# Two attention stages on one chip: key slots stored by halves, with 64-row products paired on TensorE

### What does this kernel compute?

```
# attention inside the feed-forward block: 16 heads of 8, float32
scores = q @ k.T / sqrt(8);  w = softmax(scores);  ctx = w @ v;  out1 = layernorm(x + ctx @ Wo + bo)
router = softmax(out1 @ Wr); top 2 of 8 experts; acc += gate * (gelu(out1 @ We1[e] + be1[e]) @ We2[e] + be2[e])
# the attention block: 1x3 convolution, projection, q, k and v in bfloat16, 16 heads of 8
attn = softmax(q @ k.T / sqrt(8));  o = attn @ v;  out = o @ out_w.T
```

### What was edited?

Key slots are laid out by halves of the keys: rows 0 to 63 of a head's slot hold its parts for keys 0 to 511, rows 64 to 127 the same parts for keys 512 to 1023, and the query slot holds the head's query twice, once in each half of the rows. There are no zero rows left. Each product of scores now runs over 64 rows. In a step, one bank takes two heads from the lower rows and the other bank the other two heads from the upper rows (the values are picked to match, key_tile). TensorE's order in a step becomes: scores of side 0, second half of the peak begun in the step before, the turn and any further peak, the sums of the step before (one step later than they were), scores of side 1, first half of the next peak. TWO_PEAKS goes from 8 steps to 3, so that the last peak comes in step 50 rather than 45. The probabilities of the float32 attention get four buffers rather than two, and the sums of groups 1 and 3 another bank. Products whose results nothing reads are added beside the steps of the second attention (kept_busy: one more round of four in each step, three from step 52), and the peaks of the start are computed twice or three times over; the spare products behind the last expert are taken out. The gathering and the norm of the first attention move to later steps, the router's last part, the turning of the gates and the gated bias behind the steps. The maxima's DMA, the loads of the second attention's slots and those of the parts write both halves of the rows (four DMAs for each head rather than two).

```diff
...
@@ -47,25 +47,26 @@
 N_PRODUCTS = 6
 MROW = N_PRODUCTS * HD
 VW = 32
-THREE_BANKS = 2 * 49
-UP_AT = (52, 54, 57, 60)
+THREE_BANKS = 2 * 55
+UP_AT = (59, 60, 61, 62)
 EPS0, EPS1 = 1e-5, 1e-6
 
 PRODUCTS = ((0, 0), (0, 1), (0, 2), (1, 0), (1, 1), (2, 0))
 
 FIRST_SLOTS = 3
-SLOTS = [("k", 0, 0), ("q", 0, 0), ("k", 1, 0), ("k", 0, 1), ("k", 1, 1),
-         ("q", 0, 1), ("k", 0, 2), ("k", 1, 2), ("k", 0, 3), ("k", 1, 3)]
-SLOTS_OF = [3, 10]
-FIRST_PAIRS = 5
+SLOTS = [("q", 0), ("k", 0), ("k", 1), ("q", 1), ("k", 2), ("k", 3), ("q", 2), ("k", 4), ("k", 5), ("q", 3), ("k", 6), ("k", 7)]
 FILLED = PAIRS // 2
+BY_PE = 2 * FILLED
+HALF = P // 2
 
 
 AHEAD = 11
-FILLS = (1, 1, 0, 1, 0, 1, 1, 2, 0, 0, 0, 0)
+FILLS = (1, 1, 0, 1, 0, 1, 0, 1, 1, 1, 1, 1)
 CONV_AT = {2: ("keys", 0), 4: ("keys", 1), 7: ("values", 0), 9: ("values", 1), 10: ("queries", 0)}
-TWO_PEAKS = (0, 1, 3, 7, 12, 17, 22, 27)
+TWO_PEAKS = (0, 1, 3)
 TURN_AFTER, TURN_BEFORE = 3, 4
+KEEP_AFTER = 2
+NO_PEAKS = 52
 HEAD_SCALE = (1.0 / math.sqrt(HD), 1.0 / 2.828125)
 
 TABLES = dict(exp=6, gelu=10, silu=18, sqrt=3)
@@ -141,7 +142,7 @@
                     g = n // (2 * GH)
                     due[min(t + TURN_AFTER, KT * g - TURN_BEFORE)] = "turn", g
                 n += 1
-        steps.append(items + ([due[t]] if t in due else []))
+        steps.append(([due[t]] if t in due else []) + items)
     return start, steps
 
...
@@ -356,15 +357,31 @@
         def pick(j):
             return cst[:, CST["pick"] + j:CST["pick"] + j + 1]
 
-        def own_slot(h):
-
-            return h % 2 * PAIRS + h // 2
+        def rows_of(half):
+
+            return slice(HALF * half, HALF * (half + 1))
+
+        def pair_of(s, side):
+
+            return s // BT ^ side
+
+        def key_tile(s, pair):
+
+            return BT * pair_of(s, pair) + s % BT
 
         def peak_of(n):
 
             g, m = divmod(n, 2 * GH)
-            pair, par, qt = m // 4, m // 2 % 2, m % 2
-            return g, g // GROUPS, par * GH + 2 * pair + qt, GH * (g % GROUPS) + 2 * pair + par, qt
+            return g, g // GROUPS, m, GH * (g % GROUPS) + m // 2, m % 2
+
+        def slots_before(n):
+
+            h = n // 2
+            return SLOTS.index(("k", h)) + 1 if n != 1 else FIRST_SLOTS
+
+        def sums_bank(g):
+
+            return ps[:, 6 if g in (1, 3) else 7, 0:OWN]
 
         def score_bank(n):
...
@@ -376,7 +393,7 @@
 
         def probs_of(a, step, at, width):
             if a == 0:
-                return qk2[:, step % 2, at:at + width]
+                return (qk2, qk)[step % 4 // 2][:, step % 2, at:at + width]
             return flat(qk2).bitcast(BF16)[:, step % 4 * GH * OWN + at:step % 4 * GH * OWN + at + width]
 
...
@@ -758,10 +775,8 @@
                 v.tensor_tensor(acc, o1_tok, ps[:, 6, OWN:2 * OWN], ALU.add).then_inc(S["acc_ready"], 1)
                 dve.wait_ge(S["acc_ready"], 1)
 
-            beside = {36: (lambda: heads_out(0),), 45: (expert_norm,), 47: (expert_normed,), 49: (keep_out1,),
-                      51: (route_start,), 53: (route_probs, lambda: route_best(3, 4)),
-                      54: (lambda: route_best(5, 6), route_difference), 56: (route_gates,), 58: (keep_gates,),
-                      60: (expert_bias,)}
+            beside = {49: (lambda: heads_out(0),), 52: (expert_norm,), 53: (expert_normed,), 55: (keep_out1,), 56: (route_start,),
+                      57: (route_probs, lambda: route_best(3, 4), lambda: route_best(5, 6), route_difference)}
 
...
@@ -781,7 +796,10 @@
 
 
             dve.wait_ge(S["av_steps"], KT * ALL_G)
-            v.tensor_copy(o_st[:, (ALL_G - 1) % GROUPS, :], ps[:, 7, 0:OWN]).then_inc(S["o_kept"], 1)
+            v.tensor_copy(o_st[:, (ALL_G - 1) % GROUPS, :], sums_bank(ALL_G - 1)).then_inc(S["o_kept"], 1)
+            route_gates()
+            keep_gates()
+            expert_bias()
             for e in range(EXP - 1):
                 if e == 1:
                     heads_out(1)
...
 
                 for i in range(first, end):
-                    kind, s, u = SLOTS[i]
+                    kind, n = SLOTS[i]
                     if i >= 2:
                         pe.wait_ge(S["slots_kept"], i - 1)
                     bank = slot_bank(i)
                     if kind == "k":
                         pe.wait_ge(landed["sel_k"], 16)
-                        pe.wait_ge(S["k_parts_kept"], s + 1)
+                        pe.wait_ge(S["k_parts_kept"], 2)
                         for part in range(PARTS):
-                            at = (part * FILLED + u) * P
-                            ins = mm(ps[:, bank, :], sel_k[:, at:at + P], k_parts[:, part, blk(s)], start=part == 0,
-                                     stop=part == PARTS - 1)
+                            at = (part * FILLED + n // 2) * P + n % 2 * HALF
+                            for side in range(2):
+                                ins = mm(ps[HALF * side:HALF * (side + 1), bank, :], sel_k[:, at:at + HALF],
+                                         k_parts[:, part, blk(side)], start=part == 0, stop=part == PARTS - 1)
                     else:
                         pe.wait_ge(landed["sel_q"], 16)
                         pe.wait_ge(S["q_parts_kept"], 1)
                         for m in range(2):
                             for part in range(PARTS):
-                                at = (part * FILLED + 2 * u + m) * P
-                                ins = mm(ps[:, bank, m * OWN:(m + 1) * OWN], sel_q[:, at:at + P], q_parts[:, part, :],
-                                         start=part == 0, stop=part == PARTS - 1)
+                                at = (part * FILLED + n) * P + m * HALF
+                                for side in range(2):
+                                    ins = mm(ps[HALF * side:HALF * (side + 1), bank, m * OWN:(m + 1) * OWN],
+                                             sel_q[:, at:at + HALF], q_parts[:, part, :], start=part == 0, stop=part == PARTS - 1)
...
@@ -1113,57 +1133,75 @@
                     pe.wait_ge(S["ring_free"], at - 1)
                 return 2 * (at % 2)
 
-            def peak_scores(n):
-
-                g, a, _, h, qt = peak_of(n)
-                if n % (2 * GH) == 0:
+            def kept_busy(a, step, s):
+
+                return 0 if a == 0 or s == 0 else 1 if step < NO_PEAKS else 3
+
+            def peak_start(n):
+
+                g, a, m, h, _ = peak_of(n)
+                if a == 0 and h < BY_PE:
+                    pe.wait_ge(S["slots_kept"], slots_before(n))
+                elif m == 0:
                     if a:
-                        pe.wait_ge(slots_loaded[g % GROUPS], 16 * 2 * GH)
-                    elif g < len(SLOTS_OF):
-                        pe.wait_ge(S["slots_kept"], SLOTS_OF[g])
+                        pe.wait_ge(slots_loaded[g % GROUPS], 16 * 4 * GH)
                     else:
                         pe.wait_ge(p_loaded, 16 * 4)
-                if n == GH:
-                    pe.wait_ge(S["slots_kept"], FIRST_PAIRS)
-                bank = ring_bank()
-                for f in range(2):
-                    ins = mm(ps[:, bank + f, :], qslot[a][:, own_slot(h), tile(qt)],
-                             kslot[a][:, h // 2, blk(f)], start=True, stop=True)
+                return ring_bank()
+
+            def peak_half(n, bank, half):
+
+                _, a, _, h, qt = peak_of(n)
+                rows = rows_of(half)
+                return mm(ps[:, bank + half, :], qslot[a][rows, h, tile(qt)], kslot[a][rows, h, :], start=True, stop=True)
+
+            def peak_scores(n, times):
+
+                bank = peak_start(n)
+                for half in [0, 1] * times:
+                    ins = peak_half(n, bank, half)
...
                     S["ring_full"], 1)
 
-            def key_scores(g, s, par):
-
-                a, n = g // GROUPS, 2 * (KT * g + s) + par
-                if s == par == 0:
+            def key_scores(g, s, side):
+
+                a, n = g // GROUPS, 2 * (KT * g + s) + side
+                if s == side == 0:
                     pe.wait_ge(m_loaded[g % 2], 32 * (g // 2 + 1))
                 if n >= 2:
                     pe.wait_ge(S["probs_done"], n - 1 if n < THREE_BANKS else n - 2)
                 if n == THREE_BANKS:
                     pe.wait_ge(S["ring_free"], ring.n)
-                for pair in range(GH // 2):
-                    h = GH * (g % GROUPS) + 2 * pair + par
-                    ins = mm(ps[:, score_bank(n), pair * OWN:(pair + 1) * OWN], kslot[a][:, h // 2, tile(s)],
-                             qslot[a][:, own_slot(h), :], start=True, stop=True)
+                rows = rows_of(side)
+                for m in range(GH // 2):
+                    h = GH * (g % GROUPS) + 2 * pair_of(s, side) + m
+                    ins = mm(ps[:, score_bank(n), m * OWN:(m + 1) * OWN], kslot[a][rows, h, tile(s % BT)],
+                             qslot[a][rows, h, :], start=True, stop=True)
```

(177 more changed lines are left out.)

### What did one profiled run look like?

The page is one execution under the profiler, slowest core; times in us unless marked ns, Lnnn a source line. Parts: engine busy times, 40 slices in busy tenths (PEclk is TensorE's granted clock), DMA queues, the critical chain, the costliest instruction groups (busy, mean ns, idle before and its releaser), DMA issues.

```text
span 299.7 us, 4767 instructions; the slowest of 8 cores (298.8 to 299.7 us)
## 1 busy us (share of the span) xinstructions
PE 283.4 (95%) x1752; PEld 160.9 (54%) x1752; DVE 192.4 (64%) x360; ACT 190.7 (64%) x353; POOL 57.7 (19%) x96
## 2 busy tenths in 40 slices
PE   7999999989999999899879999999999899989998
PEld 2455554537455556597635534343344444459994
DVE  3967994989605302336997798887889983514215
ACT  2489875776625537516476376676779699985442
POOL 0093060030003504101041838110110110000000
DMA  6993301000001000000126651029100000000000
GB/s 136 329 291 28 121 1 52 0 0 2 0 0 45 10 0 0 3 0 0 31 78 125 149 167 52 9 25 273 20 1 4 2 1 1 2 0 2 0 3 18
DMA packets 13495, 14.85 MB, mean 50 GB/s; under 512 B 5400, under 2 KB 10016, under 8 KB 13088
## 3 DMA queue, kind: packets, MB, share of 16 engines
q1 hardware_dynamic: 13472, 14.55, 18.6%
HBM read 13.06 MB, written 1.44 MB: 48 GB/s over the span
## 4 chain that ended last, share of the span: by engine, by line
PE 66%; DVE 18%; ACT 11%; issue 3%; DMA 1%; POOL 0%; ACTq 0%; DVEq 0%; POOLq 0%
PE ps L842 12%; DVE neg_m L672 8%; PE ps L1130 7%; PE ps L1152 6%; ACT qk L1581 6%; PE ps L1165 6%; PE ps L1227 5%; PE ps L832 5%; PE ps L1285 5%; PE ps L855 5%; PE ps L983 3%; PE ps L961 3%; PE ps L918 2%; PE ps L973 1%; DMA big<-in_L_attn_x 1%
## 5 line engine op out<-in xcount | busy, mean ns | idle before, releaser
L1581 ACT ACTIVATE qk<-ps 128x512 f32<-128x512 f32 (+1 forms) x128 | 73.5, 600 | 20.3 <-PE ps L1152 19.6
L672 DVE TENSOR_REDUCE neg_m<-ps 128x1 f32<-128x1024 f32 x64 | 76.0, 1221 | 11.0 <-PE ps L1130 10.6
L842 PE MATMUL ps<-we,wf 128*128 128x512 f32 x128 | 57.1, 594 | 0.0
L842 PEld LDWEIGHTS ps<-we,wf 128*128 128x128 f32 x128 | 23.5, 190 | 25.3 <-issue 24.9
L1329 ACT ACT_TABLE_LOAD x23 | 29.5, 1283 | 1.1 <-PEq L1917 0.7
L1152 PE MATMUL ps<-qslot,kslot 128*128 128x256 bf16 x128 | 24.4, 275 | 0.0
L1152 PE MATMUL ps<-qk,kslot 128*128 128x256 bf16 x128 | 23.0, 275 | 0.4
L1152 PEld LDWEIGHTS ps<-qslot,kslot 128*128 128x128 bf16 x128 | 10.1, 97 | 20.0 <-ACT qk L1581 9.9
L1130 PE MATMUL ps<-kslot,qslot 128*128 128x512 bf16 x64 | 19.1, 380 | 1.6 <-ACT kslot L1521 0.9
L1165 PE MATMUL ps<-qk,wf 128*32 128x256 f32 x256 | 20.5, 391 | 0.0
L1617 ACT ACTIVATE qk<-ps,cols 128x256 f32<-128x256 f32 x32 | 12.8, 473 | 11.8 <-PE ps L1227 11.7
(11 more groups left out here) (242 smaller groups left out, 451.2 us busy)
## 6 DMA issues: line engine op xcount, KB each, us to landing
we<-in_L_ffn_We SPq DMA_DIRECT2D x2, 1024.0 KB, 7.1
wf<-in_wf SPq DMA_DIRECT2D x1, 1280.0 KB, 17.5
rot<-in_rot SPq DMA_DIRECT2D x1, 1024.0 KB, 12.2
wf<-in_wf SPq DMA_DIRECT2D x1, 1024.0 KB, 14.9
w<-in_w SPq DMA_DIRECT2D x1, 960.0 KB, 9.6
kp_dram<-big SPq DMA_DIRECT2D x12, 64.0 KB
kslot<-kp_dram SPq DMA_DIRECT2D x2, 384.0 KB, 5.7
w<-in_w SPq DMA_DIRECT2D x1, 580.0 KB, 19.1
```

Source lines behind the costliest of these rows:

```text
L672: v.tensor_reduce(neg_m[:, g % 2, at:at + 1], pair, AX.X, ALU.max, negate=True).then_inc(S["ring_free"], 1)
L842: ins = mm(ps[:, bank, :], wf[:, at:at + P], src[:, blk(fc)], start=fc == 0, stop=fc == FC - 1)
L1581: fn(probs_of(a, step, par * 2 * OWN, 2 * OWN), ps[:, score_bank(n), :], ACT.Exp, scale=HEAD_SCALE[a]).then_inc(S["probs_done"], 1)
```

### How long did it take before?

| | |
|---|---|
| time, median of 3 runs | 301.57 us (301.35 to 302.03) |
| profiled execution | 301.5 us, span of its slowest core 299.7 us |
| spans of the 8 cores | 298.8 to 299.7 us |
| granted TensorE clock, mean of each core | 1.000 on all 8 |
| PE busy | 283.4 us (95%), 1752 matmuls |
| VectorE busy | 192.4 us (64%) |
| ScalarE busy | 190.7 us (64%) |
| GpSimd busy | 57.7 us (19%) |
| DMA packets | 13495, 5400 of them under 512 B, 14.85 MB |
| PE, VectorE, ScalarE busy in the stretch 210 to 220 us | 9.81, 8.74, 6.98 us |
| PE, VectorE, ScalarE busy in the stretch 250 to 260 us | 9.35, 4.54, 9.24 us |

### What was expected?

With the peak products hidden, VectorE was to become the limit while peaks remain, then ScalarE in the thin steps, ending the steps 8 us earlier. Sum: 301.6 - 8.2 + 1 (behind the steps) + 0.5 (start) = 294.9 us, range 291 to 300.5.

### What happened to the run time?

Slower: a run takes 4.1% more time than it did.

The changed kernel takes 313.71 us (312.85 to 315.89, 4 runs), the kernel before 301.59 us: ratio 1.041, interval 1.036 to 1.047, 12.1 us slower. The profiled execution took 315.89 us; its slowest core spans 314.1 us.

The account below looks back on a forecast made before the run.

Parts of the forecast that it names:

- products over different halves of the rows overlap: Float32 attention steps: 0.43 us of peak products hide behind score products, TensorE needs some 1.1 us a step.
- TensorE had 0.3 us too much in each of the 32 float32 steps: Float32 half of the steps: TensorE's sums recur every 1.54 us, against one VectorE reduction of 1.22 us.
- The last maximum: Attention steps: 53 peaks left at 171.57 us, 1.22 us each, put at 70 us, ending near 242 us.
- Start, more repeats and slots before the steps: Before the attention steps: more repeats and slots, against the pairs' gain there, cost 0 to 1 us.
- Thin steps: Some 12 steps after the last peak: 14.4 us at ScalarE's 1.2 us, up products may add 1.5 us.
- The fall of the clock: Rival in the thinner steps: TensorE's clock falls, leading toward about 305 us; slower by any way had 0.13.
- Behind the steps: Before the experts on TensorE: the gates, their turning and the bias cost about 1 us.

### Why was the prediction wrong?

The prediction was 294.9 us, 6.7 us faster; measured were 313.7 us, 12.1 us slower.

**Main cause: the order in the DMA queue, which the sum had no term for.** The forecast counted work on TensorE, VectorE and ScalarE, and no wait for a transfer. The change needs a head's parts in both halves of the rows, so the loads of the second attention's slots double from 32 to 64 DMAs, and each takes some 0.45 us to issue from the one queue that the maxima also use. (The maxima are what the exponentials subtract; a group of four heads can't begin its steps without them.) The 2 MB of expert weights go out behind the second group of these loads, at 208.3 us instead of 198.7: 5.1 us because the maxima ahead of these loads come that much later, 4.5 us because of the loads. The faster steps want the fourth group's maxima at the same time as before, 211 us, and these stand right behind the weights. TensorE stops for 8.4 us in the slowest core (3.8 to 8.4 us in the eight), and its granted clock is 0.63 from 210 to 220 us and 0.86 from 220 to 230 us. With the weights alone issued earlier the kernel took 304.3 us: 9.4 of the 12.1 us are the stop and the half clock behind it. Put into the kernel before, which has no 64-row products, a late issue of the weights cost 7.4 us by itself. On the queue the Trainium skill, "DMA: Bandwidth & Descriptors", section Queues, rings and completion order, says that each DMA engine takes the descriptors of one ring in order; the trace agrees, TensorE getting the maxima, two writes of 6 KB, 9.4 us after their issue began, behind 2 MB at 216 GB/s. How much of this is the late issue and how much the transfer behind the weights' bytes isn't separated: a write of the maxima from another queue wasn't run.

**That products over different halves of the rows overlap: right.** A half peak (64 rows) and a score product start 0.01 us apart, and where TensorE isn't held up its pattern of a step returns after 1.14 us, forecast 1.1.

**That TensorE had 0.3 us too much in each of the 32 float32 steps: right, where its clock is whole.** With the weights issued earlier the second to fourth group gained 6.8 us together, at 1.36 to 1.5 us a step. The first group stayed near its 14.0 us, 13.8 us in the changed kernel's slowest core, and that is the clock: in the profiled executions of the changed kernel and of its variants this group takes 12.8 us in every core whose clock stays whole, 13.4 to 13.9 us with 3.4 us at half clock, and 14.2 to 14.5 us with 6.8 us of it. Where it is whole, the pairs (half a peak beside a score product) gain 1.2 us here too. TensorE waits 0.83 and 0.67 us around the first scores of the steps (0.45 us at most in the kernel before), but in all eight cores alike, so why the clock falls in seven of them is open. The last maximum, forecast for 242 us, came at 248.0 us with the weights issued earlier, 4.5 us of that by the late beginning, and at 258.3 us in the changed kernel.

**Start, more repeats and slots before the steps, forecast 0 to 1 us: mis-sized.** The steps begin 5.2 us later in the slowest core (175.1 against 169.9 us). The timeline of the changed kernel shows the work that comes in:

```profile
151.78 1.49 PE L1073 MATMUL ps<-big,we 128*64 128x512 bf16 x12
...
153.82 0.84 PE L1082 MATMUL ps<-big,we 128*64 128x256 bf16 x12
...
165.45 0.23 PE L1168 MATMUL ps<-ident_b,m_split 128*24 128x128 bf16 x1 [1.38 <-POOL m_split L1734]
...
166.38 0.82 PE L1156 MATMUL ps<-kslot,qslot 64*128 64x512 bf16 x6
```

Two key slots (twelve products) take 1.49 us, no more than their 1.46 us before. But there are four fillings of query slots (L1082) instead of two, with some 0.77 us each on the chain; a peak computed three times takes 0.82 us, one over all rows took 0.60; and TensorE waits 1.38 us for the first group's split maxima, 0.38 before. With the repeats taken out alone the steps began 2.1 us earlier, and the kernel took 312.4 us. Two query fillings (1.5 us) and the longer wait (1.0 us) would be 2.5 us more, an estimate from these rows that wasn't run; 0.6 us stay open.

**Thin steps, those behind the last maximum: mis-sized.** The last 12 steps were put at 15.9 us; they take 17.6 us where the clock stays whole, 19.9 us in the slowest core, and took 14.7 us before. Where the first expert's up products stand in a step, they, the extra rounds and the scores are one TensorE chain of 1.82 us:

```profile
273.86 0.70 PE L1265 MATMUL ps<-stage_t,we 128*128 128x256 f32 x2
...
274.81 0.51 PE L1200 MATMUL ps<-qk,big 128*32 128x256 bf16 x12
...
275.68 0.70 PE L1265 MATMUL ps<-stage_t,we 128*128 128x256 f32 x2
```

The fall of the clock, which the prediction named as a rival without a price, is real there in two of eight cores: in the slowest TensorE is busy for 9.63 of 10 us at a clock of 0.66. Without the extra rounds it is worse: the kernel took 319.5 us, at half clock through the last group in every core.

**Behind the steps, forecast 1 us: mis-sized, 2.4 us.** The gates reach TensorE late, and the gathering of the second attention now comes behind the first down products:

```profile
278.32 1.28 ACT L1354 ACT_TABLE_LOAD   x1
...
280.82 0.38 PE L1237 MATMUL ps<-cst,gates 128*8 128x128 f32 x2 [0.57 <-DVE gates L766]
...
282.00 0.71 PE L1244 MATMUL ps<-be,g_t 8*128 8x128 f32 x4
...
282.63 2.05 PE L1325 MATMUL ps<-we,qk 128*128 128x128 f32 x16
...
284.61 1.07 PE L1213 MATMUL ps<-stage,cst 128*32 128x256 f32 x16
```

From the table load to the first down product are 4.3 us, 3.3 before; and the 1.07 us of gathering, which stood within those 3.3 us before, now come on top.

Core 3 of the version with the weights issued earlier, set against the kernel before, shows what is left without the stop. It loses 4.5 us by the late beginning, 3.2 us in the last two groups and 2.4 us behind the steps, 10.1 us together; the first six groups gain 8.4 us. That is 1.7 us slower by the spans. By the ratio it is 2.7 us: the slowest core of that version takes 1.5 us more, with half clock from 248.4 to 255.3 us. So even without the stop the pairs' gain is spent on what was put beside them.

### What carries over to other kernels?

When a change doubles small DMAs or shifts a stage, write down for each transfer on the same queue when it goes out and when it is wanted: two 6 KB writes right behind 2 MB cost 9.4 us here, while the pairs gained 6.8 us in their best 24 steps. Big loads that nobody waits for go out while the queue is empty. Before adding slots, repeats or extra products "beside" a stage, ask in that stage itself whether TensorE has room; and judge filler products by a run without them, since they may cost time or save more.

### What did the runs show of the hardware that was not expected?

- The clock fell without a stop. Without the extra rounds, TensorE's last 10 us at whole clock before the fall that held through the last group had 7.6 to 8.2 us of busy time and no gap over 0.5 us (cores 0 to 5); at half clock the same kind of work then filled 10.00 of 10 us. In the changed kernel the 10 us around the start of group 6, still at whole clock, had 8.3 to 8.4 us of busy time in every core, and the clock fell in two and held in six. The kernel before had 9.35 us between 250 and 260 us, and its clock never fell. What decides isn't shown.
- The stop was longer in the odd-numbered cores of the changed kernel: group 2 took 19.2 to 19.3 us in cores 1, 3, 5 and 7, and 14.6 to 16.2 us in cores 0, 2, 4 and 6. Why is open.
- In the kernel before, with the weights issued late, a stop of 4.5 us was followed by half clock from 213.9 to 220.8 us, and group 3 lost 2.2 us more: there a late DMA cost more than its wait.
